# A two-layer decoder on one core: recurrent gates as columns, and a written-out step order

## Chip, cores and metric

The kernel runs on one core of one Trainium2 chip. The metric is the device time in microseconds of one execution, the median of three runs. One further execution was recorded by the hardware profiler; all rows below come from it.

## What is computed

The input x has 4 batches of 256 positions with 128 features. Six residual blocks follow one another, each on a layer norm of x: causal self-attention with 16 heads of 8 (attention 0), cross-attention to 64 context rows (attention 1), a feed-forward block with one expert per group of tokens, a recurrent block (the one changed), self- and cross-attention together (4 and 5), and a mixture of 8 experts. The recurrent block, an mLSTM, is in the reference:

```python
def step(carry, inp):
    C, n, m = carry
    q_t, k_t, v_t, zi_t, zf_t, o_t = inp
    m_t = jnp.maximum(zf_t + m, zi_t)
    i_p = jnp.exp(zi_t - m_t)
    f_p = jnp.exp(zf_t + m - m_t)
    C_t = f_p[:, None, None] * C + i_p[:, None, None] * (v_t[:, :, None] * k_t[:, None, :])
    n_t = f_p[:, None] * n + i_p[:, None] * k_t
    Cq = jnp.einsum('bij,bj->bi', C_t, q_t)
    denom = jnp.maximum(jnp.abs(jnp.sum(n_t * q_t, axis=-1, keepdims=True)), 1.0)
    h = o_t * Cq / denom
    return ((C_t, n_t, m_t), h)
```

Both kernels compute it without the loop. With cumf the running sum of the gate zf, a = zi - cumf, and g the running maximum of a, position t takes from position s <= t the weight exp(a_s - g_t) times the product of k_s and q_t.

## The kernel before

The work is cut into 555 steps; a name such as sc.4.2.1 is the kind, the stage, the batch and the chunk. Each step has parts on TensorE (P), ScalarE (A), VectorE (D) and GpSimd (G). Every engine goes through one common list, ORDER, and does its own part of each step, waiting on semaphores for the parts of others; so an engine never does a later step while it waits for an earlier one. `the_order()` makes ORDER from the lengths of the parts written in `the_steps()`, with a length of the way to the end and a table of advances AHEAD by kind and pair of batches. The same function gives each step a PSUM bank (two narrow, two wide) and a slot in each pool of buffers. Batches go in pairs, 0 and 2 ahead of 1 and 3, because the experts work on pairs.

The kinds that matter here: `lna`, `lnb` (norm: statistics and power on GpSimd, then the scaling); `presets0`, `presets1`, `presets4` (fills on GpSimd); `ropea`, `ropeb` (query and key norms and rotation, last part on GpSimd); `kcx` (four copies of the context keys, each with the rows of other heads masked out, `kcm`, L807 on GpSimd; planned at 5.0 us); `sc`, `pv` (scores with exponential, L922, in attentions 0 and 4 with a causal mask on GpSimd, L815; then the product with the values); `mxs`, `mxc`, `mxe` (row maxima of the scores, L1207 and L1194); `p3a`, `p3b` (recurrent q, k, v, output gate), `rows` (gates), `ml.b.0` to `ml.b.3` (weights, values, transpose, output projection); `ws`, `w2s` (splitting of expert weights in halves); `ga` to `gd` (gate of the experts); `xs`, `mup`, `hs`, `mdown` (the experts, L1722 and L1735).

In the recurrent block before, the two gates are a 65th output row of q and of k. VectorE adds their biases (L1254) and step `rows` runs on that one partition: scan for the sum, subtraction, scan for the maximum, sign change (L1270, L1271, L1272, L1274). Step ml.b.0 spreads the two rows over a 128x384 block by products with a row of ones (L1669, L1670) and adds a mask of -1e30 by another product (L1671); L1672 makes the products of k and q. ScalarE takes the exponential (L965) and VectorE multiplies (L1280).

Of the kernel before, what the change touches and what calls it, by code (L numbers as in the profile page):

```python
# [13 lines left out]
P = 128  # L41
# [29 lines left out]
CST = columns(("ident", P), ("causal_nat", P), ("causal_tr", P), ("rowmask", 4),  # L71
              ("iota", NE), ("cos", 2 * HD), ("sin", 2 * HD))
WA = columns(("qkv", 192), ("wo0", P))
WB = columns(("wq1", P), ("wo1", P), ("attn_w", P), ("next_w", P), ("wqi3", DH + 1),
             ("wkf3", DH + 1), ("wvo3", 2 * DH), ("wk4", P), ("wq4", P), ("wv4", P),
# [8 lines left out]

class Uses:

# [26 lines left out]

class Slots:


# [12 lines left out]

# [3 lines left out]

        return self.at[holder][2]

# [7 lines left out]

# [4 lines left out]

def the_steps():


# [10 lines left out]

# [7 lines left out]

# [20 lines left out]

# [19 lines left out]

# [25 lines left out]

# [14 lines left out]
    for b in every:  # L255
# [6 lines left out]

# [3 lines left out]
        add(("rows", b), [("p3a", b)], ("D", 2.0))  # L266
        add(("ml", b, 0), [("rows", b)], ("P", 2.3), ("A", 0.5), ("D", 0.6))
# [8 lines left out]

# [12 lines left out]

# [7 lines left out]


# [21 lines left out]


STEPS, TAKE, GIVE = the_steps()

LOADED = {"lna0": 4.2, "kck": 7.5, "kcv": 7.5, "casts": 3.7, "presets0": 3.7}
HOP = 0.25


# [3 lines left out]
              "p3a": 2, "p3b": 2, "q4": 1, "k4": 1, "tk4": 1, "qc4": 1, "v4": 1, "ga": 1, "gc": 1,  # L331
              "gd": 1, "mdown": 1, "sc": 1, "mxc": 1, "mxs": 1, "fup": 1, "mup": 2}


def fills(step):

# [16 lines left out]

# [4 lines left out]


def table_of(step):  # L360

    return TABLES.get("sc" if step[0] == "sc" else kind_of(step))


def pair_of(step):

    if step[0] in ("kck", "kcv", "kct", "kcx", "ws", "w2s", "casts", "presets0"):
# [8 lines left out]
    return b % 2  # L376


def the_order():


    after = {s: [] for s in STEPS}
    for s, (deps, _, behind) in STEPS.items():
        for dep in deps + behind:
            after[dep].append(s)
    way = {}

    def to_end(s):
        if s not in way:
            own = sum(t + HOP for _, t in STEPS[s][1])  # L390
            way[s] = max((to_end(n) + (own if s in STEPS[n][0] else 0) for n in after[s]), default=own)
        return way[s]

    for s in reversed(list(STEPS)):
        to_end(s)
    left = {s: len(deps) + len(behind) for s, (deps, _, behind) in STEPS.items()}
    ends = {}
    free = dict.fromkeys("PADG", 0.0)

    released = {pool: [0.0] * n for pool, n in HELD.items()}  # L400
    banks = [0.0] * BANKS
    at = {}
    rank = {s: PULL * way[s] + AHEAD.get(kind_of(s), (0, 0))[pair_of(s)] for s in STEPS}
    ready = [s for s in STEPS if not left[s]]
    order = []
    table = None

    def choice(times, allowed, t, narrow=0):

        best = None  # L410
        for n in allowed:
            if times[n] is not None:
                when = max(times[n], t)
                if best is None or when < best[1] - PREFER * (best[0] < narrow <= n):
                    best = n, when
        return best

    while ready:
        best = None
        for s in ready:  # L420
            t = max((ends[dep] for dep in STEPS[s][0]), default=LOADED.get(kind_of(s), 0.0))
            slots = []
            for pool, holder in TAKE.get(s, ()):
                found = choice(released[pool], range(HELD[pool]), t)
                if found is None:
                    break
                slots.append(found[0])
                t = found[1]
            else:
                if fills(s):  # L430
                    found = choice(banks, range(NARROW, BANKS) if wide(s) else range(BANKS), t, NARROW)
                    if found is None:
                        continue
                    bank, t = found
# [1395 lines left out]
```

## Time and profile before

| | us |
|---|---|
| median of 3 runs (lowest, highest) | 411.26 (409.95, 411.87) |
| time of the profiled execution | 413.93 |
| its span, first to last instruction | 412.2 |
| TensorE busy | 333.0 |
| VectorE busy | 299.7 |
| ScalarE busy | 234.1 |
| GpSimd busy | 130.5 |

The span is what the rows cover; the device time of the same execution lies a little above it. TensorE's mean granted clock is 0.846 of full speed. PE is TensorE, PEld its weight loads, DVE VectorE, ACT ScalarE, POOL GpSimd. Busy times do not add up to a span, since the engines work beside one another.

### The profile page before, as it was taken

What the parts mean: (1) busy time and instruction counts of PE and PEld (TensorE: products, weight loads), DVE (VectorE), ACT (ScalarE), POOL (GpSimd) and SP (SyncE); (2) the same over time, 40 slices, a digit from 0 to 9 for tenths busy, and PEclk for the clock granted to TensorE, in tenths of its full rate; (3) what the DMA queues carried; (4) which work ended last, traced back from release to release, by engine and by line L of the source; (5) the groups of instructions that cost most, each with busy time, mean ns of one, the idle gap of its engine ahead of it and who ended that gap; (6) DMA issues with size and microseconds to landing.
All of it is one profiled execution on the core that took longest, in us unless ns stands there. A gap on an engine that the chain in (4) does not pass through costs nothing.

```text
span 412.2 us, 8585 instructions
## 1 busy us (share of the span) xinstructions
PE 333.0 (81%) x3064; PEld 217.4 (53%) x3064; DVE 299.7 (73%) x750; ACT 234.1 (57%) x378; POOL 130.5 (32%) x202
## 2 busy tenths in 40 slices
PE   1653969968888895786889996769978998999994
PEld 1531335635587573643456554445534776777773
DVE  5983155879877749899983569997884777866664
ACT  1444788576645323142543564245596787878882
POOL 5888548633224913300311420005115012000000
PEclk9975689999999955598585589865898999999999
DMA  7910000000005320000000000000000000000000
GB/s 215 420 51 1 2 2 2 2 1 2 2 2 205 115 90 0 1 2 2 0 2 1 2 2 0 2 1 2 2 2 2 2 2 1 2 27 2 2 2 27
DMA packets 4188, 12.33 MB, mean 30 GB/s; under 512 B 490, under 2 KB 2802, under 8 KB 3122
## 3 DMA queue, kind: packets, MB, share of 16 engines
q1 hardware_dynamic: 4146, 11.77, 7.9%
q8 instruction: 26, 0.43, 0.4%
q14 instruction: 16, 0.13, 0.1%
HBM read 11.24 MB, written 0.52 MB: 29 GB/s over the span
## 4 chain that ended last, share of the span: by engine, by line
PE 41%; DVE 16%; issue 5%; ACT 4%; POOL 1%; DVEq 0%; ACTq 0%; POOLq 0%
PE double L1722 9%; PE single L1735 9%; PE single L1403 4%; DVE mx L1207 3%; PE single L1395 3%; PE outs L1496 3%; PE double L1609 2%; ACT hid L1001 2%; PE outs L1504 2%; PE double L1605 1%; DVE xn L1079 1%; PE double L1446 1%; DVE mxc L1194 1%; PE double L1669 1%; PE double L1672 1%
## 5 line engine op out<-in xcount | busy, mean ns | idle before, releaser
L922 ACT ACTIVATE region_p<-double 128x1024 f32<-128x1024 f32 x64 | 63.4, 1032 | 20.8 <-PE double L1446 10.9
L815 POOL TENSOR_SCALAR_AFFINE_SELECT region_p<-region_p 128x512 f32<-128x512 f32 (+1 forms) x48 | 38.5, 802 | 82.2 <-ACT region_p L922 80.4
L1366 DVE TENSOR_TENSOR tmp<-hid,tmp 128x1024 f16<-128x1024 f32 x32 | 39.5, 1233 | 23.1 <-ACT tmp L1011 22.7
L1001 ACT ACTIVATE hid<-double,b1s 128x512 f32<-128x512 f32 x64 | 40.2, 679 | 17.1 <-PE double L1722 17.1
L1735 PE MATMUL single<-w,tmp 128*128 128x128 f16 x768 | 45.5, 219 | 2.7 <-issue 2.1
L1735 PEld LDWEIGHTS single<-w,tmp 128*128 128x128 f16 x768 | 43.7, 98 | 7.1 <-issue 4.3
L1722 PE MATMUL double<-xnT,w 128*128 128x512 f16 x168 | 39.4, 379 | 0.4 <-ACT hid L1001 0.4
L1079 DVE TENSOR_SCALAR xn<-x,mv,rstd 128x128 f32<-128x128 f32 x64 | 28.1, 491 | 13.1 <-POOL rstd L773 8.6
L765 POOL TENSOR_SCALAR rstd<-mv 128x2 f32<-128x2 f32 x24 | 7.3, 305 | 92.1 <-DVE mv L1071 91.2
L1011 ACT ACTIVATE tmp<-hid 128x1024 f16<-128x1024 f32 x32 | 33.8, 1057 | 1.7
L1207 DVE TENSOR_REDUCE mx<-double 128x4 f32<-128x1024 f32 (+1 forms) x24 | 29.4, 1226 | 3.0 <-PE double L1609 2.1
L1496 PE MATMUL outs<-region_p,vst 128*32 128x256 f32 x256 | 27.7, 527 | 0.0
L1722 PEld LDWEIGHTS double<-xnT,w 128*128 128x128 f16 x168 | 15.6, 98 | 16.8 <-issue 1.0
L807 POOL TENSOR_SCALAR kcm<-kcT,cst 128x1024 f16<-128x1024 f16 x8 | 23.0, 2881 | 1.7 <-DVE kcT L1137 1.0
L1403 PE MATMUL single<-wb,xnT 128*128 128x128 f32 (+1 forms) x96 | 19.4, 341 | 4.9 <-ACT xnT L872 1.9
L1395 PE MATMUL single<-ident,qn 128*128 128x128 f16 x136 | 13.4, 252 | 10.4 <-POOL kn L799 5.7
L1395 PE MATMUL single<-cst,xn 128*128 128x128 f32 x38 | 9.0, 337 | 15.5 <-DVE xn L1079 13.7
L1403 PEld LDWEIGHTS single<-wb,xnT 128*128 128x128 f32 x96 | 16.6, 247 | 8.9 <-issue 8.5
L1194 DVE TENSOR_REDUCE mxc<-double 128x16 f32<-128x1024 f32 x16 | 19.6, 1224 | 1.2 <-PE double L1588 0.8
L1375 DVE SCALAR_TENSOR_TENSOR x<-single,comb,x 128x128 f32<-128x128 f32 x64 | 18.0, 344 | 3.3 <-PE single L1735 3.2
L1395 PEld LDWEIGHTS single<-ident,qn 128*128 128x128 f16 x136 | 10.6, 115 | 14.3 <-issue 13.6
L878 ACT ACTIVATE qkT<-single 128x512 f16<-128x512 f16 x14 | 8.4, 598 | 15.6 <-PE single L1395 15.5
(260 smaller groups left out, 690.7 us busy)
## 6 DMA issues: line engine op xcount, KB each, us to landing
w<-in_w1a SPq DMA_DIRECT2D x2, 1024.0 KB, 10.8
w<-in_w2a SPq DMA_DIRECT2D x2, 1024.0 KB, 12.7
w<-in_w1b SPq DMA_DIRECT2D x2, 1024.0 KB, 5.0
w<-in_w2b SPq DMA_DIRECT2D x2, 1024.0 KB, 7.5
row<-in_row SPq DMA_DIRECT2D x1, 800.0 KB, 6.8
wb<-in_wb SPq DMA_DIRECT2D x1, 709.0 KB, 8.0
x<-in_x SPq DMA_DIRECT2D x4, 128.0 KB, 2.9
out<-x SPq DMA_DIRECT2D x4, 128.0 KB, 1.9
```

The costliest lines, as they stand in the source:

```text
L815: then(g.affine_select(out=v, in_=v, compare_op=ALU.is_ge, fill=0.0, base=0, pattern=[[0, n], [1, P]], channel_multiplier=-1), "prob_masked")
L922: a.activation(probs[:, slot("prob", key), :], psum(step), ACT.Exp, scale=SCALE).then_inc(psum_done[PSUM.slot(step)], 1)
L1001: a.activation(hid0[:, slot("hid0", (h, e, n)), cols], psum(step)[:, cols], ACT.Relu, bias=b1s[:, c:c + 1]).then_inc(psum_done[PSUM.slot(s ...
L1011: a.activation(dst.rearrange("p c n -> p (c n)"), hid0[:, slot("hid0", (h, e, n)), :], ACT.Copy).then_inc(sem("hidden_high"), 1)
L1079: ins = v.tensor_scalar(xn[:, dst, t, :], x[:, t, :], mv[:, h, t, 0:1], rstd[:, h, n, t:t + 1], ALU.subtract, ALU.mult)
L1207: gives(step, v.tensor_reduce(dst, psum(step).rearrange("p (r g k) -> p r g k", r=2, k=k), X, ALU.max))
L1366: then(v.tensor_tensor(hid[:, 1].rearrange("p c n -> p (c n)"), hid0[:, slot("hid0", (h, e, n)), :], hid[:, 0].rearrange("p c n -> p (c n) ...
L1395: ins = nc.tensor.transpose(dst[:, n * P:(n + 1) * P], blk, identity)
L1403: ins = mm(dst[:, i * n:(i + 1) * n], l, rhs, start=True, stop=True)
L1496: ins = mm(dst[rows_of(m), J * T:(J + 1) * T], vals(2 * J + m // 2, 2 * jj + m % 2, 0), pr[:, m * T:(m + 1) * T], start=jj == 0, stop=False)
L1722: ins = mm(two(dst[:, cc * 512:(cc + 1) * 512]), w1s[e][:, ws, c * P:(c + 1) * P], xs[:, h, x_part], start=k == 0, stop=k == 2)
L1735: ins = mm(dst[:, i * P:(i + 1) * P], hid1[:, w, part_h, c, i * P:(i + 1) * P], w2s[e][:, part_w, c, :], start=c == k == 0, stop=c == HC - ...
```

## The change

The gates become two more columns of the product of x with the v and output-gate weights, so they stand with positions on the partitions. The running sum is a product with a triangle of ones (and, for the second tile, one with a full block of ones over the first). A product of the column, broadcast, with the identity puts the row a on all 128 partitions; VectorE scans its maximum there, starting each partition from its own value; ScalarE's exponential takes a as its bias and a scale of -1; GpSimd sets the part above the diagonal to 0. The constant causal_tr and the row of ones go; the triangle and the block of ones join the weights in wb, and gate_bias is loaded to all partitions.

The order of the steps is now a written list, `ORDER_OF_STEPS`; a function `places()` only goes through it and gives each step the bank and the slots that are free first. A table LENGTHS replaces the lengths of the parts of most kinds; it has no entry for kcx, presets0, presets1 and presets4.

```diff
-        add(("rows", b), [("p3a", b)], ("D", 2.0))
-        add(("ml", b, 0), [("rows", b)], ("P", 2.3), ("A", 0.5), ("D", 0.6))
+        add(("rows", b), [("p3b", b)], ("P", 0.5), ("D", 0.1))
+        add(("ml", b, 0), [("rows", b)], ("P", 1.1), ("D", 0.6), ("A", 0.7), ("G", 0.5), ("D", 0.6))
...
 tensor:
-                    for n, w in enumerate(("wqi3", "wkf3")):
-                        ins = mm(dst[0:DH + 1, n * T:(n + 1) * T], W(w), xnT[:, 1, toks(b)],
+                    for n, w in enumerate(("wq3", "wk3")):
+                        ins = mm(dst[0:DH, n * T:(n + 1) * T], W(w), xnT[:, 1, toks(b)],
...
+                elif kind == "rows":
+                    pe.wait_ge(sem("gates_ready"), count(("p3b",), ("p3b", b)))
+                    dst, z = take(step), gates3[:, slot("mlstm", b), :, 1]
+                    mm(dst[:, 0:1], W("running"), z[:, 0:1], start=True, stop=True)
+                    mm(dst[:, 1:2], W("all_before"), z[:, 0:1], start=True, stop=False)
+                    mm(dst[:, 1:2], W("running"), z[:, 1:2], start=False, stop=True).then_inc(psum_full, 1)
                 elif kind == "ml" and step[2] == 0:
+                    for i in range(2):
+                        mm(dst[:, i * P:(i + 1) * P], inputs3[:, w, i:i + 1].to_broadcast([P, P]), ident,
+                           start=True, stop=True)
                     for kt, (at, n) in enumerate(((0, T), (T, P))):
-                        o, ts = dst[:, at:at + n], slice(T - n, T)
-                        mm(o, rowa[:, w, kt * P:(kt + 1) * P], one_row[:, 0:n], start=True, stop=False)
-                        mm(o, one_row[:, 0:P], rowg[:, w, ts], start=False, stop=False)
-                        mm(o[:, 0:P], identb[:, :], causal_tr[:, :], start=False, stop=True)
                         ins = mm(dst[:, 512 + at:512 + at + n], kT3[:, w, kt * P:(kt + 1) * P],
...
 vector:
-                    zi, zf = zif[w][:, 0:T], zif[w][:, T:2 * T]
-                    then(v.tensor_tensor_scan(cumf, one_row, zf, 0.0, ALU.mult, ALU.add))
-                    then(v.tensor_tensor(rowa[:, w, :], zi, cumf, ALU.subtract))
-                    then(v.tensor_tensor_scan(cumf, rowa[:, w, :], rowa[:, w, :], -3.0e38,
-                                              ALU.max, ALU.max))
-                    then(v.tensor_scalar(rowg[:, w, :], cumf, -1.0, None, ALU.mult), "rows_ready")
+                    gives(step, v.tensor_tensor(inputs3[:, w, :], gates3[:, w, :, 0], psum(step)[:, 0:2],
+                                                ALU.subtract))
                 elif kind == "ml" and step[2] == 0:
+                    a = psum(step)[:, 0:T]
+                    then(v.tensor_tensor_scan(highest[:, w, 0:T], a, inputs3[:, w, 0:1].to_broadcast([P, T]),
+                                              -3.0e38, ALU.max, ALU.max))
+                    then(v.tensor_scalar(highest[:, w, T:T + P], highest[:, w, P:T],
+                                         inputs3[:, w, 1:2], None, ALU.max), "scan_ready", wait=False)
+                    dve.wait_ge(sem("decay_masked"), 2 * recurrent(0, step))
                     gives(step, v.tensor_tensor(weight[:, w, :], decay[:, w, :],
...
 scalar:
-                    then(a.activation(decay[:, slot("mlstm", step[1]), :], psum(step)[:, 0:384],
-                                      ACT.Exp), "decay_ready")
+                    for i, (at, n) in enumerate(((0, T), (T, P))):
+                        ins = a.activation(decay[:, w, at:at + n], highest[:, w, at:at + n], ACT.Exp,
+                                           bias=inputs3[:, w, i:i + 1], scale=-1.0)
...
 gpsimd:
+                elif kind == "ml" and step[2] == 0:
+                    pool.wait_ge(sem("decay_ready"), recurrent(0, step))
+                    for i in range(2):
+                        o = decay[:, slot("mlstm", step[1]), i * T:i * T + P]
+                        then(g.affine_select(out=o, in_=o, compare_op=ALU.is_ge, fill=0.0, base=0,
+                                             pattern=[[1, P]], channel_multiplier=-1), "decay_masked")
```

The list begins and, around the recurrent block, goes:

```
lna.0.2 lna.0.0 lna.0.3 lna.0.1 presets0.0 lnb.0.2 lnb.0.0 casts.0 tr.0.0 lnb.0.3 kck.1 presets1.0
tr.0.2 qkv.0 kct.1 lnb.0.1 ropea.0 qkv.2 ropeb.0 tr.0.1 tr.0.3 qkv.1 ropea.2 qkv.3 ropeb.2 tq0.0.0
tq0.0.1 ropea.1 sc.0.0.0 kcv.1 sc.0.0.1 sc.0.0.2 sc.0.0.3 pv.0.0.0 tq0.2.0 tq0.2.1 ropeb.1 pv.0.0.1
sc.0.0.4 sc.0.2.0 pv.0.0.2 sc.0.0.5 ropea.3 pv.0.0.3 kcx.1 pv.0.0.4 pv.0.2.0 sc.0.2.1 pv.0.0.5
...
presets4.2 ml.2.2 ml.2.3 qc4.0 tk4.0 tr3.3 lna.4.2 v4.0 q4.0 ml.1.0 lnb.4.2 p3a.3 tq.5.0 tq.4.0
ml.1.1 tr.4.2 p3b.3 mxs.0.0 ml.1.2 mxs.0.1 mxs.0.2 mxs.0.3 mxs.0.4 kcx.4 mxs.0.5 rows.3 presets4.3
mxe.4.0 mxc.5.0.0 k4.2 tqm.4.0 ml.3.0 mxc.5.0.1 ml.1.3 tk4.2 q4.2 sc.4.0.0 sc.4.0.1 lna.4.1 qc4.2
sc.4.0.2 lnb.4.1 tq.4.2 pv.4.0.0 sc.4.0.3 mxe.5.0 mxs.2.0 ml.3.1 sc.4.0.4 tqm.5.0 pv.4.0.1 mxs.2.1
```

Before, the corresponding pieces of the order are:

```
... lnb.0.3 tr.0.3 ropeb.0 ropea.2 kct.1 kcx.1 qkv.1 qkv.3 ropeb.2 tq0.0.0 tq0.0.1 ropea.1 sc.0.0.0 ...
... fup.3 lnb.3.2 kct.4 kcx.4 fdown.2 tr3.0 tr3.2 p3a.0 p3b.0 rows.0 p3a.2 p3b.2 rows.2 fdown.3 ml.0.0 ...
... mxs.0.5 mxc.5.0.1 tq.4.2 mxe.4.0 mxs.2.0 mxs.2.1 tqm.4.0 mxs.2.2 mxs.2.3 mxs.2.4 mxs.2.5 mxe.4.2 ...
```

In the new list the transpose of the last batch's last norm, tr.6.3, stands behind mdown.0.5; before it stood behind mdown.0.3.

## Rows read from the trace of the kernel before

**Rows 1.** The page: totals, then busy tenths and clock in 40 slices.
```profile
span 412.2 us, 8585 instructions
PE 333.0 (81%) x3064; PEld 217.4 (53%) x3064; DVE 299.7 (73%) x750; ACT 234.1 (57%) x378; POOL 130.5 (32%) x202
...
PE   1653969968888895786889996769978998999994
...
PEclk9975689999999955598585589865898999999999
```

**Rows 2.** Table by stretches; the column names are its first line.
```profile
core 0: us, PE busy (x) PEld busy (x) DVE busy (x) ACT busy (x) POOL busy (x), PEclk, DMA share, GB/s
...
180.00:195.00 15.00, 10.59 (x86) 5.59 (x84) 14.12 (x22) 4.47 (x9) 0.00 (x0) 0.89 0.00 1
195.00:210.00 15.00, 12.54 (x91) 6.89 (x92) 14.18 (x25) 7.91 (x12) 4.55 (x6) 0.66 0.00 0
...
225.00:240.00 15.00, 15.00 (x144) 8.29 (x148) 6.35 (x19) 9.97 (x14) 5.54 (x7) 0.50 0.00 1
...
255.00:270.00 15.00, 10.06 (x80) 5.83 (x81) 14.08 (x34) 4.28 (x8) 1.66 (x3) 0.82 0.01 2
```

**Rows 3.** Timeline of GpSimd, 15 to 62 us: start, length, line, operation.
```profile
23.66 11.80 POOL L807 TENSOR_SCALAR kcm<-kcT,cst 128x1024 f16<-128x1024 f16 x4 [0.99 <-DVE kcT L1137]
...
37.91 1.48 POOL L815 TENSOR_SCALAR_AFFINE_SELECT region_p<-region_p 128x512 f32<-128x512 f32 x2
...
47.48 0.64 POOL L815 TENSOR_SCALAR_AFFINE_SELECT region_p<-region_p 128x512 f32<-128x512 f32 x1 [0.81 <-ACT region_p L922]
```

**Rows 4.** Timeline of VectorE, start of the kernel.
```profile
37.94 0.96 DVE L1099 TENSOR_TENSOR tmp<-tmp 128x320 f32<-128x320 f32 x1 [6.80 <-POOL kn L799]
```

**Rows 5.** Timeline of VectorE, 132 to 232 us: gates of the first batches.
```profile
136.18 0.88 DVE L1254 TENSOR_SCALAR tmp<-single,gate_bias 1x256 f32<-1x256 f32 x2 [1.70 <-ACT tmp L872]
...
137.99 0.69 DVE L1270 TENSOR_TENSOR_SCAN tmp<-one_row,tmp 1x256 f32<-1x256 f32 x1
...
139.88 0.28 DVE L1274 TENSOR_SCALAR tmp<-tmp 1x256 f32<-1x256 f32 x1
...
143.18 1.49 DVE L1272 TENSOR_TENSOR_SCAN tmp<-tmp 1x256 f32<-1x256 f32 x1
```

**Rows 6.** Timeline of TensorE, 132 to 262 us.
```profile
140.22 0.69 PE L1669 MATMUL double<-one_row,tmp 1*128 1x256 f32 x2 [0.54 <-DVE tmp L1274]
...
141.43 0.70 PE L1672 MATMUL double<-tmp 64*128 64x256 f32 x2
...
170.99 0.63 PE L1395 MATMUL double<-cst,xn 128*128 128x128 f32 x2
...
220.17 1.22 PE L1669 MATMUL double<-one_row,tmp 1*128 1x256 f32 x2
...
222.39 1.22 PE L1672 MATMUL double<-tmp 64*128 64x256 f32 x2
223.54 0.79 PE L1669 MATMUL double<-one_row,tmp 1*128 1x128 f32 x2
...
229.14 0.69 PE L1682 MATMUL single<-tmp 128*128 128x65 f32 x2
```

**Rows 7.** Groups by line and form, 120 to 230 us: busy us, mean ns, idle before.
```profile
L922 ACT ACTIVATE region_p<-double 128x1024 f32<-128x1024 f32 x10 | 10.0, 1026 | 6.8 <-PE double L1446 6.6
L1207 DVE TENSOR_REDUCE mx<-double 128x4 f32<-128x1024 f32 x8 | 9.8, 1226 | 0.4
...
L815 POOL TENSOR_SCALAR_AFFINE_SELECT region_p<-region_p 128x512 f32<-128x512 f32 x6 | 4.0, 667 | 33.9 <-ACT region_p L922 33.8
...
L965 ACT ACTIVATE tmp<-double 128x384 f32<-128x384 f32 x4 | 2.0, 492 | 14.0 <-PE double L1672 14.0
...
L1163 DVE TENSOR_TENSOR x<-x,single 128x256 f32<-128x256 f32 x2 | 0.8, 418 | 0.3 <-DVE x L1246 0.3
...
L1293 DVE TENSOR_TENSOR tmp<-tmp,double 128x2 f32<-128x2 f32 x2 | 0.3, 158 | 0.1
```

More of the change, by code:

```diff
@@ L357, in kind_of @@
     return f"{step[0]}{step[1]}" if step[0] in staged else step[0]
+STEPS = {s: (after, measured(s, parts), behind) for s, (after, parts, behind) in STEPS.items()}
 def table_of(step):
@@ L365, in pair_of @@
 def pair_of(step):
-    if step[0] in ("kck", "kcv", "kct", "kcx", "ws", "w2s", "casts", "presets0"):
+    if step[0] in ("kck", "kcv", "kct", "kcx", "ws", "w2s", "casts", "presets0", "presets1"):
         return 0
@@ L375, in pair_of @@
         b = step[2]
[L376 to L398, printed above, removed]
+    return b
@@ L400, in the_order, with places @@
+def places():
+    order = [tuple(int(part) if part.isdigit() else part for part in name.split("."))
+             for name in ORDER_OF_STEPS.split()]
+    assert len(order) == len(STEPS) and set(order) == set(STEPS)
+    ends, at, table = {}, {}, None
+    free = dict.fromkeys("PADGS", 0.0)
     released = {pool: [0.0] * n for pool, n in HELD.items()}
     banks = [0.0] * BANKS
-    at = {}
-    rank = {s: PULL * way[s] + AHEAD.get(kind_of(s), (0, 0))[pair_of(s)] for s in STEPS}
-    ready = [s for s in STEPS if not left[s]]
@@ L405, in the_order @@
[L405 to L434, printed above, removed]
-                    slots.append(bank)
-                t = max(t + HOP, free[STEPS[s][1][0][0]])
-                key = t - rank[s]
-                if table_of(s) not in (None, table):
-                    key += SWITCH
-                if best is None or key < best[0]:
-                    best = (key, s, t, slots)
-        assert best is not None, "the steps hold each other up"
-        _, s, t, slots = best
-        ready.remove(s)
-        order.append(s)
-        for (pool, holder), n in zip(TAKE.get(s, ()), slots):
-            at[pool, holder] = n
-            released[pool][n] = None
@@ new lines, in earliest @@
+    def earliest(times, allowed, t):
+        open_ = [(max(times[n], t), n) for n in allowed if times[n] is not None]
+        assert open_, "the steps hold each other up"
+        when, n = min(open_)
+        return n, when
+    for s in order:
+        after, parts, behind = STEPS[s]
+        assert all(d in ends for d in after + behind), s
+        t = max([LOADED.get(kind_of(s), 0.0)] + [ends[d] for d in after])
+        for pool, holder in TAKE.get(s, ()):
+            at[pool, holder], t = earliest(released[pool], range(HELD[pool]), t)
+        for pool, holder in TAKE.get(s, ()):
+            released[pool][at[pool, holder]] = None
@@ L449, in the_order @@
         if fills(s):
-            at["psum", s] = slots[-1]
-        for n, (engine, dur) in enumerate(STEPS[s][1]):
+            at["psum", s], t = earliest(banks, range(NARROW if wide(s) else 0, BANKS), t)
+        for n, (engine, dur) in enumerate(parts):
             t = max(t, free[engine])
@@ L456, in the_order @@
             t = free[engine] = t + dur
+            t += HOPS[engine]
             if fills(s) and n == reading_part(s):
-                banks[slots[-1]] = t
-            t += HOP
-        ends[s] = t - HOP
+                banks[at["psum", s]] = t
+        ends[s] = t
         for pool, holder in GIVE.get(s, ()):
-            released[pool][at[pool, holder]] = ends[s]
-        for n in after[s]:
-            left[n] -= 1
-            if not left[n]:
-                ready.append(n)
-    return order, at, max(ends.values())
@@ L701, in biased, with recurrent @@
                        if s[0] == "lnb" and s[1] in (1, 3, 4))
+        def recurrent(n, step):
+            return sum(1 for s in ORDER[:INDEX[step] + 1] if s[0] == "ml" and s[2] == n)
         two = lambda ap: ap.rearrange("p (i n) -> p i n", i=2)
```

129 lines of the change are left out of this document (83 added, 46 removed), and 36 rows, old and new, of tables (AHEAD, LENGTHS).

## Prediction

> **What bounds the kernel now.** I read the page first [rows 1]: a span of 412.2 us, TensorE busy 333 us (81%) and VectorE 300 us (73%), no engine full. The line of tenths shows where TensorE idles: the first four slices (to 41 us), and several sixes to eights between 155 and 330 us; from 350 us it is at nines to the end. The clock line shows fives, the half level of 1.2 GHz, in the same regions. Then the table by stretches of 15 us [rows 2], where the reader is to see two regimes that take turns. In 180:195 and 195:210 VectorE is full (14.1 and 14.2 of 15) and TensorE idles 4.4 and 2.5 us; in 225:240 TensorE is full at clock 0.50 and VectorE does 6.35 us; in 255:270 VectorE is full again (14.1) with TensorE idle 4.9 us. From 350 us TensorE alone bounds (the experts). So work taken off VectorE pays only in the first kind of stretch, work taken off TensorE in the second.
>
> Early on the timeline of GpSimd [rows 3] shows the context mask (step kcx.1, L807) from 23.66 to 35.46 us, and the first causal mask of attention 0 only at 37.91. VectorE idles 6.8 us behind the same engine [rows 4].
>
> The recurrent gates stand in [rows 5]: for one batch VectorE adds the biases (0.88 us) and then makes four operations on a single partition, from 137.99 to 140.16. TensorE then builds the 384 exponents with products of one row [rows 6].
>
> **Change, part 1: the gates.** Removed from VectorE for each of four batches: 0.88 + 2.17 = 3.05 us [rows 5]. Added: the gate add (128x4) and the subtraction (128x2), 0.16 each by the small operation in [rows 7]; the scan, with the 256 columns of the old one at 137.99 (0.69 us); and a maximum over 128 columns, at most the 0.28 of the sign change of 256 at 139.88. No row shows a scan on 128 partitions or from PSUM. Below, the two cost 0.9 us; above, half as much again as the rows, 1.5. I take 1.0, since one row of 256 columns (0.88 for two, [rows 5]) and 128 rows of 256 (0.42, [rows 7]) cost VectorE the same. Sum added 1.3 us; saved 1.7 us a batch, 6.9 us in all (5 to 7). The cast of causal_tr and the set of one_row go too, at a time when the weights are awaited: nothing.
>
> TensorE loses the six products of a batch: those over 256 columns from 220.17 to 222.39, and the second set, over 128, which by its L1669 (0.79 against 1.22) is 0.65 of that, 1.4: 3.6 us at the half clock [rows 6]; at the full one the first set is 140.22 to 141.43, 1.2 us, so 2.0 for both. It gains two 128x128 float32 products with the identity (two took 0.63 us at the half clock, [rows 6]) and three of one column with whole 128x128 weights. No row has one column: two of 65 columns took 0.69 us at the half clock [rows 6], so three cost at most 1.0; below, 0.5, about half of that, as the weights must still go in. I take 0.9. Net at the half clock -3.6 + 0.63 + 0.9 = -2.1 us a batch, at the full one about -1.1. The two more columns of vo and the one less of q and k: nothing.
>
> ScalarE does one exponential over 384 columns in 0.49 us [rows 7]; cut in two it costs between 0.49 and 0.98: +0.15. GpSimd gets two masks of 128x128: one of 512 columns takes 0.67 us [rows 7]; a quarter of it, 0.17, is the floor, 0.67 the ceiling; I take 0.35 each: +0.7 us a batch, where it is mostly idle. But both now stand on the path: VectorE, ScalarE, GpSimd, VectorE, in place of ScalarE, VectorE. Where nothing else is at hand that is 1.0 + 0.15 + 0.7 + two or three hand-overs (0.25 each, my estimate from the gaps between such rows), 2.5 us after the products; against it 0.88 + 2.17 - 0.3 = 2.7 us less ahead of them. For one batch alone a tie; what pays is the second batch behind it in the same engines. For the first two batches (136 to 151 us, all one chain, [rows 5, 6]) VectorE saves 3.4, and TensorE 3.2 at its half clock; I take -5 (0 to -7). For the other two VectorE has room, and TensorE's saving counts, 2.1 + 1.1: -3 (-1 to -4). Gates: -8 us.
>
> **Change, part 2: the order.** The step kinds are the same, 555 of them; only the sequence and the slots differ, and these follow.
> Start: all four first norms now come ahead of presets0, and kcx.1 moves from ahead of ropeb.2 to behind the masks of chunks 0.0.0 to 0.0.5 and 0.2.0. These seven masks start about 9 us earlier (the 11.8 us less what ropeb.2 and a table load still need, my estimate). But then the same 11.8 us lie ahead of mask number eight. In the old order the seventh mask is done at 48.1 us [rows 3]; in the new one seven are done at about 37 (the exponentials take 1.03 us each, [rows 7], from about 28), and the eighth starts at about 49, where the old one's stood as well. A stall moved, not removed: -0.5 us (-5 to +4). The new table of lengths has no entry for kcx, so the plan still counts it at 5.0 us.
> kcx.4 moves from the free time at 134 us to behind lnb.4.2, with mxc.5.0.0 soon needing it. Its cover is VectorE's queue between: six reductions of attention 4 at 1.23 us [rows 7] and about twenty smaller operations (ml.1.1, p3a.3, p3b.3, mxe.4.0), 5 us at some 0.25 each, 12.4 us against 11.8: costed at nothing; without that cover up to +6.8 us, what the plan has left out. Behind it on GpSimd wait presets4.3 and the masks of ml.3.0 and sc.4.0.
> Middle (175 to 296 us): mxs.2 and mxs.1 now alternate with score and value chunks instead of running as blocks, and ws.2 to ws.7 are spread. That puts VectorE's work of 180:210 beside TensorE's of 210:240. At best it fills the idle of the three VectorE-bound stretches, 4.4 + 2.5 + 4.9 = 11.8 us [rows 2]; in the worst case nothing, as each chain also waits on itself. I take -5 (0 to -12).
> End: the last norm's transpose now comes two experts later in the sequence, so these fill the gaps that the 7 and the two 8s in the last tenths show [rows 1], some 5 us: -1.5 (0 to -4).
> Order: -7 us.
>
> Sum on the profiled execution: 412.2 - 8 - 7 = 397.2 us span; its own time was 413.93, which lies 1.7 above its span and 2.7 above the median of the runs, 411.26. So 411.26 - 15 = **396.3 us**. Adding the ends would give -28 to +8; they will not all fall one way.
>
> One thing could stretch VectorE beside kcx.4. In [rows 5] a scan takes 1.49 us beside the L807 of GpSimd, where the one at 137.99 took 0.69: 0.8 us lost. Some ten operations of ml.1.1, p3b.3 and mxe.4.0 and an expert split fall beside kcx.4 in the new order; if half of them lost as much, the cover of kcx.4 would still hold, but VectorE's own queue would be 4 us longer where it bounds. That is the second half of rival B. The Trainium skill, page "SBUF — State Buffer", section "SBUF: two separate sides", says that a VectorE operation with two SBUF inputs and a GpSimd operation that reads SBUF exclude each other for a whole instruction. By that rule the trace's stretched scan is a case of it, and up to 2.9 us could go each time; by the row it was 0.8.
>
> **Rivals.**
> A, the forecast: both parts pay, 389 to 400 us; chance 0.48.
> B, the gates pay and kcx.4 takes the order's share back: it runs late against its cover (3 us of the possible 6.8) and stretches VectorE (4 us). For it: a planned 5.0 us that takes 11.8 [rows 3]. Against: its cover, as counted, just holds. 411.3 - 8 - 7 + 7 = 403 us; chance 0.20.
> C, the order pays in full: idle 11.8 and the end 3, with fewer half-clock stretches: 411.3 - 8 - 15 = 388, or a little less; for it 225:240 with TensorE full at 0.50 and VectorE idle; chance 0.15.
> D, slower, by TensorE's clock. With work spread thin TensorE never fills; in [rows 2] it has 0.50 to 0.66 wherever VectorE leads or has just led, save 180:195. The clocks of [rows 2] (0.89, 0.66, 0.50, 0.82) say that 44% of such time passes at the full level, of the 121 us from 175 to 296 some 53, and TensorE is busy in 80% of it, 42 us. At half a product takes 1.22 us where it takes 0.69 at full [rows 6], so up to +30 us, of which 11 go into idle time: +19. With two thirds of it: +12.5 - 8 = +4.5, 416 us. It decides once over 22 of the 53 us fall to the half level. Against: shorter total work and fewer blocks. Chance 0.09.
> E, the change does not do what it says: the longer path of ml.0 eats what it saves, and the order gives nothing, 411 us; chance 0.05. The remaining 0.03 lies below 384.
>
> **Numbers.** A, B, C and what lies below make faster by over 0.5% 0.86; E is within 0.5%, 0.05; D is slower, 0.09. Half a per cent is about what a measurement of this kernel can tell from no change. The range takes in A, B and most of C: 385 to 408 us; the forecast's own is 389 to 400.
>
> **What would show it.** The gates: four scans of 128x256 at about 0.7 us and no L1254 or one-partition rows; ml.0's exponent products at 0.6 us; VectorE's total near 293, TensorE's below 330. The start: kcm at about 37 us with the first causal mask near 29. The middle: no 15 us stretch with TensorE full and VectorE under 7. The forecast is wrong if mxc.5.0.0 waits for kcm, if the clock's fives grow, or if the scan on 128 partitions takes more than 1 us.

## The result, and the profile after

The kernel with the change takes 380.22 us, the median of ten executions (379.21 to 383.2), beside 410.89 us (406.8 to 414.71) for the kernel before on the same chip. The ratio is 0.929, with a 95% interval of 0.925 to 0.933. So the change takes off some 30 us where 15 were forecast, and the time lies below the range given. The profiled execution took 379.15 us, with a mean granted clock of 0.903 where it had been 0.846. Ratios and intervals, here and below, leave out executions more than 1.5% above the fastest of their kernel and medians do not, so the two can differ by a few us.

The page of the kernel after, the lines that answer to [rows 1]:

```profile
span 377.3 us, 8587 instructions
PE 307.3 (81%) x3064; PEld 206.0 (55%) x3064; DVE 284.7 (75%) x741; ACT 233.2 (62%) x380; POOL 132.7 (35%) x209
...
PE   0756539988879995796779878878989998999993
...
PEclk9995857998999996669586999999999999999999
```

The span is TensorE's busy time and its idle time, 333.0 + 79.2 us before and 307.3 + 70.0 after. So 25.7 us of the 34.9 are busy time of TensorE that became shorter, with as many instructions (3064), and 9.2 us are idle time. Behind the 22nd slice (208 us) the clock line has nothing but nines, where [rows 1] have, behind their 20th (206 us), three fives, a six and five eights.

Stretches of the kernel after, with the columns of [rows 2] and for the same times:

```profile
180.00:195.00 15.00, 11.02 (x74) 8.12 (x70) 11.37 (x22) 4.51 (x8) 7.48 (x10) 0.73 0.01 1
195.00:210.00 15.00, 13.80 (x140) 7.08 (x139) 13.47 (x30) 7.88 (x12) 5.97 (x9) 0.67 0.01 1
...
225.00:240.00 15.00, 12.23 (x169) 7.27 (x162) 14.17 (x32) 8.99 (x14) 4.06 (x7) 1.00 0.01 2
...
255.00:270.00 15.00, 13.62 (x163) 7.19 (x157) 14.00 (x51) 11.26 (x20) 3.11 (x5) 1.00 0.00 1
```

From 195 us on the two regimes that took turns are gone. VectorE is near full in 225:240, where it did 6.35 us, and TensorE does 12.2 and 13.6 us beside it at the full clock.

VectorE of the kernel after, by time (start, length, line), answering to [rows 5]; the last two rows come from later parts of the same timeline:

```profile
137.83 0.16 DVE L1104 TENSOR_TENSOR tmp<-double,gate_bias 128x4 f32<-128x4 f32 x1
...
139.50 0.16 DVE L1113 TENSOR_TENSOR tmp<-tmp,single 128x2 f32<-128x2 f32 x1
...
141.38 0.69 DVE L1119 TENSOR_TENSOR_SCAN tmp<-double,tmp 128x256 f32<-128x256 f32 x1
142.10 0.29 DVE L1121 TENSOR_SCALAR tmp<-tmp 128x128 f32<-128x128 f32 x1
144.11 0.56 DVE L1124 TENSOR_TENSOR tmp<-tmp,double 128x384 f32<-128x384 f32 x1 [1.72 <-POOL tmp L706]
...
183.99 0.98 DVE L1062 CAST qn<-mx 128x32 f16<-128x32 f32 x1
...
193.82 0.42 DVE L1010 TENSOR_TENSOR x<-x,single 128x256 f32<-128x256 f32 x1
```

Here the reader is to see a gate that costs VectorE 0.16 + 0.16 + 0.69 + 0.29 = 1.30 us, and at 144.11 the wait for the path over ScalarE and GpSimd. The row at 193.82 closes the recurrent block of batch 1 (ml.1.3). Its counterpart before is this row of VectorE's timeline:

```profile
234.87 0.42 DVE L1163 TENSOR_TENSOR x<-x,single 128x256 f32<-128x256 f32 x1 [2.88 <-issue]
```

It comes 41 us earlier after the change, the largest shift among the rows that add to x. By the same kind of row, attention 0 ends for batch 3 at 86.6 before and 88.9 after, attention 1 at 114.0 and 114.9, attention 5 for batch 0 at 256.3 and 243.7, for batch 3 at 337.0 and 313.6. The gain begins with the feed-forward block of batches 1 and 3, whose last row on VectorE stands at 160.4 and 168.3 before and at 135.6 and 136.8 after; the recurrent block of batches 0 and 2 ends near where it did (158.5 and 161.1, then 152.5 and 162.2). Everything is won from 115 us on, and most of it through batches 1 and 3.

TensorE of the kernel after, as in [rows 6], at four places:

```profile
54.38 1.08 PE L1325 MATMUL outs<-region_p,vst 128*32 128x256 f32 x8 [6.31 <-POOL region_p L688]
...
138.05 0.38 PE L1488 MATMUL single<-tmp,wb 128*128 128x1 f32 x2 [0.45 <-DVE tmp L1104]
138.52 0.36 PE L1490 MATMUL single<-tmp,wb 128*128 128x1 f32 x2
...
184.98 1.01 PE L1416 MATMUL double<-kcm,qcT 128*128 128x256 f16 x4 [1.69 <-issue]
```

GpSimd, answering to [rows 3]; the last row is kcx.4:

```profile
32.16 0.73 POOL L688 TENSOR_SCALAR_AFFINE_SELECT region_p<-region_p 128x512 f32<-128x512 f32 x1 [2.90 <-ACT region_p L788]
...
41.65 11.97 POOL L681 TENSOR_SCALAR kcm<-kcT,cst 128x1024 f16<-128x1024 f16 x4
53.69 2.51 POOL L688 TENSOR_SCALAR_AFFINE_SELECT region_p<-region_p 128x512 f32<-128x512 f32 x3
...
173.20 11.68 POOL L681 TENSOR_SCALAR kcm<-kcT,cst 128x1024 f16<-128x1024 f16 x4
```

Groups of the kernel after by line and form over the whole span (busy us, mean ns, idle before), answering to [rows 7]:

```profile
L933 DVE TENSOR_SCALAR xn<-x,mv,rstd 128x128 f32<-128x128 f32 x64 | 22.2, 417 | 7.4 <-POOL rstd L652 4.8 <-POOL rstd L650 2.0
...
L1119 DVE TENSOR_TENSOR_SCAN tmp<-double,tmp 128x256 f32<-128x256 f32 x4 | 2.8, 691 | 1.1 <-PE double L1501 0.9
...
L706 POOL TENSOR_SCALAR_AFFINE_SELECT tmp<-tmp 128x128 f32<-128x128 f32 x8 | 2.4, 294 | 14.6 <-ACT tmp L831 14.3
...
L831 ACT ACTIVATE tmp<-tmp 128x256 f32<-128x256 f32 x4 | 2.0, 510 | 12.6 <-DVE tmp L1121 12.6
```

### The profile page after: what moved, and what is told of

It is laid out like the page before. It is cut to its first block, busy times and chain, and to the rows that moved or that the text cites. A ratio compares the mean times of both kernels' runs of the same rounds, so it can differ in the third digit from the quotient of the medians.

```text
span 377.3 us, 8587 instructions
## 1 busy us (share of the span) xinstructions
PE 307.3 (81%) x3064; PEld 206.0 (55%) x3064; DVE 284.7 (75%) x741; ACT 233.2 (62%) x380; POOL 132.7 (35%) x209
## 4 chain that ended last, share of the span: by engine, by line
PE 29%; DVE 19%; issue 4%; ACT 2%; POOL 0%; DVEq 0%; ACTq 0%; POOLq 0%
PE single L1563 11%; PE double L1550 10%; DVE mx L1053 6%; DVE mxc L1040 2%; PE single L1229 2%; PE single L1236 1%; DVE w L1184 1%; ACT hid L865 1%; PE outs L1325 1%; PE double L1276 1%; PE double L1436 1%; DVE y L998 1%; DVE xn L933 1%; PE double L1432 1%; DVE sums L992 1%
## 5 line engine op out<-in xcount | busy, mean ns | idle before, releaser
L788 ACT ACTIVATE region_p<-double 128x1024 f32<-128x1024 f32 x64 | 64.3, 1025 | 25.2 <-PE double L1269 10.2
L688 POOL TENSOR_SCALAR_AFFINE_SELECT region_p<-region_p 128x512 f32<-128x512 f32 (+1 forms) x48 | 39.8, 829 | 53.0 <-ACT region_p L788 51.4
L1325 PE MATMUL outs<-region_p,vst 128*32 128x256 f32 x256 | 22.8, 435 | 6.7 <-POOL region_p L688 6.7
L933 DVE TENSOR_SCALAR xn<-x,mv,rstd 128x128 f32<-128x128 f32 x64 | 22.2, 417 | 7.4 <-POOL rstd L652 4.8
L681 POOL TENSOR_SCALAR kcm<-kcT,cst 128x1024 f16<-128x1024 f16 x8 | 23.1, 2885 | 0.8
L1236 PE MATMUL single<-wb,xnT 128*128 128x128 f32 (+2 forms) x104 | 19.0, 308 | 1.7 <-ACT kT L749 1.6
L1236 PEld LDWEIGHTS single<-wb,xnT 128*128 128x128 f32 x104 | 15.3, 210 | 5.5 <-issue 5.0
L1010 DVE TENSOR_TENSOR x<-x,single 128x256 f32<-128x256 f32 x15 | 6.3, 421 | 15.8 <-PE single L1236 13.9
L1269 PE MATMUL double<-qkT 32*128 32x512 f16 x48 | 10.8, 468 | 7.7 <-ACT region_p L788 4.6
## 6 DMA issues: line engine op xcount, KB each, us to landing
w<-in_w1a SPq DMA_DIRECT2D x2, 1024.0 KB, 12.2
```

The costliest lines, as they stand in the source:

```text
L688: then(g.affine_select(out=v, in_=v, compare_op=ALU.is_ge, fill=0.0, base=0, pattern=[[0, n], [1, P]], channel_multiplier=-1), "prob_masked")
L788: a.activation(probs[:, slot("prob", key), :], psum(step), ACT.Exp, scale=SCALE).then_inc(psum_done[PSUM.slot(step)], 1)
L933: ins = v.tensor_scalar(xn[:, dst, t, :], x[:, t, :], mv[:, h, t, 0:1], rstd[:, h, n, t:t + 1], ALU.subtract, ALU.mult)
L1236: ins = mm(dst[:, i * n:(i + 1) * n], l, rhs, start=True, stop=True)
L1325: ins = mm(dst[rows_of(m), J * T:(J + 1) * T], vals(2 * J + m // 2, 2 * jj + m % 2, 0), pr[:, m * T:(m + 1) * T], start=jj == 0, stop=False)
```

## The experiments

Every run was taken beside the kernel before on the same chip (medians 411.4 to 412.8 us there); ratios are to it, with 95% intervals. Two orders occur, `old` (the list that the kernel before goes through) and `new`. A run that mixes them takes one up to a step and the remaining steps in the sequence of the other. The diffs are shortened: the lists stand under these two names.

### Which part

The gates alone, in the old order:

```diff
-ORDER_OF_STEPS = new
+ORDER_OF_STEPS = old
```

> The new gates with the step order of the kernel before. Theory 1 (the order is the cause, the gates are worth what was forecast): about -8 us against the kernel before, 403 us, VectorE's total near 285 us, and the clock as uneven as before (mean near 0.85). Rival theory 2 (the gates' shorter chain is the cause of most of the -31 us): 392 us or less.

Measured: 410.62 us (407.92 to 411.4), ratio 0.994 (0.987 to 1.001). VectorE is busy 291.0 us and TensorE 323.4, 8.7 and 9.6 less than before: the work went, the time hardly did, and less than either expectation had. This run also takes its banks and slots from `places()`, so whatever these are worth is within its 2 us.

The order alone, with the old gates (their four steps keep the old parts, and the slots are given anew):

```diff
-        add(("rows", b), [("p3b", b)], ("P", 0.5), ("D", 0.1))
+        add(("rows", b), [("p3a", b)], ("D", 2.1))
```

> The old gates (one partition, products of one row) with the new order. Theory 1: most of the gain stays, 386 to 391 us, and TensorE's clock is at the full level from about 215 us on. Rival theory 2: 400 us or more.

Measured: 398.87 us (397.87 to 399.33), ratio 0.966 (0.960 to 0.973), 14 us, between the two expectations. TensorE is busy 322.4 us with the same products as before, 10.6 less. The two add up to 16.4 us by their ratios; together they give 29.3. Some 13 us come only when both are made. What the old gates do in the new order is seen on TensorE's timeline of this run, and on VectorE's:

```profile
143.76 1.22 PE L1672 MATMUL double<-one_row,tmp 1*128 1x256 f32 x2 [5.96 <-DVE tmp L1277]
...
154.29 1.22 PE L1672 MATMUL double<-one_row,tmp 1*128 1x256 f32 x2 [2.16 <-DVE tmp L1277]
```

```profile
149.98 0.56 DVE L1283 TENSOR_TENSOR tmp<-tmp,double 128x384 f32<-128x384 f32 x1 [4.79 <-ACT tmp L968]
...
151.72 0.68 DVE L1273 TENSOR_TENSOR_SCAN tmp<-one_row,tmp 1x256 f32<-1x256 f32 x1
```

The exponents' products start at 143.76, behind a wait of 6 us for the one-partition operations, and at half the clock; the new gates have their scan going at 141.38. The second batch shows why the order matters here. The old order has rows.2 ahead of ml.0.0, the new one behind it. So VectorE first waits 4.8 us for the exponential of ml.0.0 (149.98), and the one-partition operations of rows.2 come only then, all ahead of the second batch's products at 154.29. The new gates have a single subtraction of 0.16 us at that place. By the rows that add to x, the recurrent block of batch 0 ends at 162.3 us with the old gates in the new order and at 152.5 with the new ones, that of batch 3 at 237.1 and 216.9. In the old order the gates move these two rows by 1.8 and 5.2 us only (158.5 to 156.7, 241.5 to 236.3).

Then the gates' cost put back into the new kernel, on one engine, the other, and both:

```diff
+                    for time in range(3):
                         then(v.tensor_tensor_scan(highest[:, w, 0:T], a, inputs3[:, w, 0:1].to_broadcast([P, T]),
```

> The new kernel with the scan of ml.0 made three times (+1.4 us of VectorE a batch, 5.5 us in all). Both repeats together cost 13.6 us. Theory A1 (the stretch is one chain, each us on either engine counts once): 385 to 387 us. Theory A2 (the clock, which falls when TensorE waits, makes VectorE's time cost double): 389 us or more.

```diff
-                    for i in range(2):
+                    for i in 4 * [0, 1]:
                         mm(dst[:, i * P:(i + 1) * P], inputs3[:, w, i:i + 1].to_broadcast([P, P]), ident,
```

> The new kernel with the products with the identity in ml.0 made four times (+1.9 us of TensorE a batch at the half clock, +1.1 at the full one). Theory A1: 385 to 388 us. Theory A2: 384 us or less, since TensorE's work keeps its own clock up.

> The new kernel with the removed work put back as repeats in ml.0: the products with the identity four times (about +1.9 us of TensorE a batch at the half clock) and the scan three times (+1.4 us of VectorE a batch). Nothing else changes. Theory A (each us of the gates' work costs several, by waits and by the clock): 393 us or more, as with the old gates in this order (398.9). Theory B (what costs is not the amount of work but that the old gates' steps stand on engines and in places for which this order was not made): 382 to 389 us.

Measured: 387.42 us with the scans (ratio 0.950, 0.940 to 0.961), 387.05 with the products (0.951, 0.939 to 0.963), 393.86 with both (0.958, 0.951 to 0.965). Beside 380.22 these are +7.2, +6.8 and +13.6 us. By the ratios, whose intervals span 6 to 10 us here, they are +9, +9 and +12. The scans add 2 x 0.69 = 1.4 us a batch, 5.5 in all, so each us put back costs one or a little more. The medians of the two add up to that of the pair, as if VectorE and TensorE took turns on one chain there; by the ratios the pair costs less than the sum, so how far one hides behind the other is not settled.

### Where in the order

The old order up to the end of attention 1, then the new one, with the new gates:

```diff
+ORDER_OF_STEPS = old[:upto("op.1.3")] + [s for s in new if s not in old[:upto("op.1.3")]]
```

> New gates; the old order through op.1.3 (attentions 0 and 1 of all batches, to about 114 us), then the new one. Both traces reach that point within 1 us of each other. Forecast of the start (a stall moved, not removed): within 3 us of the new kernel, 378 to 383 us. Rival (the start sets up the rest): 386 us or more.

Measured: 380.65 us (378.33 to 383.02), ratio 0.927 (0.920 to 0.933): the new kernel's time. The new start is worth nothing that this can tell.

The opposite: the new order through nxb.3 (ahead of the recurrent block), through ml.3.2 (near its end), and through mup.0.0.0 (the first expert), then the old one:

```diff
+ORDER_OF_STEPS = new[:upto(cut)] + [s for s in old if s not in new[:upto(cut)]]
```

> New gates; the new order through step nxb.3, the end of the feed-forward block of all four batches, and from there the remaining steps in their old sequence. In the trace of the new kernel the feed-forward of batches 1 and 3 ends 25 to 32 us earlier than before. Theory 3 (this early end is what lets the second pair fill the first one's gaps): 388 us or less. Rival (the mixing of maxima and score chunks later on is what counts): 398 us or more.

> New gates; the new order through ml.3.2, almost the end of the recurrent block of all batches, then the remaining steps in their old sequence. With the cut at nxb.3 it was 415 us, with the cut at the first expert 397. Theory: the recurrent stretch itself (its batches close together) gives the 17 us between them: 397 to 401. Rival: the mixing of maxima with score chunks after it gives them: 410 us or more.

> New gates; the new order up to the first expert product mup.0.0.0, then the remaining steps in their old sequence. Theory (the last 11 us of the gain come from the two experts that stand ahead of the last batch's end): 389 to 392 us. Rival (the end is bound by TensorE's work and its sequence is worth nothing): 380 to 383 us.

Measured: 415.5 us (ratio 1.008, 1.000 to 1.016), 406.96 (0.988, 0.984 to 0.992) and 396.53 (0.961, 0.954 to 0.968). And the old order through ml.3.3, and through mup.0.0.0, then the new one:

> New gates; the old order through ml.3.3 (end of the recurrent block), then the new one. The counterpart of the run that is new to there and old after it (407 us). Theory (what comes after the recurrent block is worth the larger share by itself): 386 to 392 us. Rival (only a matched start and end pay): 400 us or more.

> New gates; the old order to the first expert product, then the new one. Counterpart of new_to_experts (397 us, where the old end cost 16 us). Theory (the end counts by itself): 395 to 400 us. Rival (the old end was only a bad match for the new start, and each end goes with its start): 407 us or more.

Measured: 404.66 us (ratio 0.990, 0.980 to 1.000) and 409.3 (1.006, 1.000 to 1.012). The end of the feed-forward block of batches 1 and 3 some 25 us earlier, which new_to_nxb has too, is then not enough: with the old sequence behind it the time grows. Beside the new gates in the old order (410.62 us, ratio 0.994), the new head through ml.3.2 gives 3.7 us by the medians (2.6 by the ratios), the new tail behind ml.3.3 6.0 (1.6), the whole list 30.4 (27). The new tail needs the new head: with the old one, batch 1 leaves its recurrent block at 228.65 us and batch 3 at 235.04, as with the gates alone (230.00 and 236.27), 35 us and 18 us later than in the new kernel. Nor is the new head enough: new_to_rec has batch 1 out at 194.13 us, like the new kernel, and takes 406.96. The end alone (behind mup.0.0.0) gives 1.3 us by the medians and loses 5 by the ratios, with intervals that touch: small, and its sign open. The 16 us that new_to_experts is slower than the new kernel are then hardly the price of the end; they look like that of a seam: steps that the two lists place differently around the cut leave 265:285 thin, with TensorE busy 11.7 us of 20 and VectorE 12.9. The run new_to_rec has such a place too, 210:225, with TensorE busy 9.3 us of 15 and VectorE 9.5. So differences between cuts are not the prices of the parts between them.

Last, the new kernel with the score products of the row maxima as blocks again:

```diff
-... mxe.5.0 mxs.2.0 ml.3.1 sc.4.0.4 tqm.5.0 pv.4.0.1 mxs.2.1 sc.4.0.5 pv.4.0.2 ws.2 pv.4.0.3 tr.4.1 mxs.2.2 ...
+... mxe.5.0 mxs.2.0 mxs.2.1 mxs.2.2 mxs.2.3 mxs.2.4 mxs.2.5 ml.3.1 sc.4.0.4 tqm.5.0 pv.4.0.1 sc.4.0.5 ...
```

(mxs.1 and mxs.3 likewise.)

> The new kernel with one edit of the order: the six maxima steps of attention 4 of batches 2, 1 and 3 stand as blocks behind their first one, instead of between the score and value chunks. Theory (the alternation is what keeps both engines and the clock up): 388 us or more, VectorE-bound stretches and half-clock stretches are back between 205 and 285 us. Rival (the alternation is a detail; what the long search found is the distance between the chains of the batches): 384 us or less.

Measured: 391.79 us (391.37 to 395.77), ratio 0.965 (0.949 to 0.980), so 11.6 us of the gain (14.7 by the ratios) go with this one edit, which has no seam between two lists. Its stretches, with the columns of [rows 2]:

```profile
195.00:210.00 15.00, 12.90 (x92) 5.66 (x90) 14.10 (x26) 4.08 (x5) 3.96 (x6) 0.50 0.00 1
210.00:225.00 15.00, 13.88 (x172) 8.61 (x176) 10.33 (x30) 12.22 (x22) 2.36 (x3) 0.85 0.01 2
225.00:240.00 15.00, 11.74 (x99) 5.13 (x92) 12.41 (x23) 5.17 (x7) 4.04 (x7) 0.71 0.00 1
```

VectorE swings between 14.1 and 10.3 us again and the clock between 0.50 and 0.85. The whole middle, 195 to 290 us, in the kernel before:

```profile
195.00:290.00 95.00, 81.60 (x663) 47.72 (x664) 72.83 (x179) 45.67 (x72) 22.84 (x33) 0.69 0.00 1
```

in mx_blocks:

```profile
195.00:290.00 95.00, 81.93 (x822) 44.36 (x816) 78.69 (x189) 55.65 (x85) 24.93 (x35) 0.79 0.01 1
```

in new_to_rec:

```profile
195.00:290.00 95.00, 76.73 (x738) 43.36 (x738) 72.89 (x174) 49.60 (x76) 21.55 (x32) 0.76 0.01 1
```

and after:

```profile
195.00:290.00 95.00, 83.20 (x975) 49.13 (x975) 88.00 (x211) 68.33 (x102) 29.66 (x40) 0.95 0.01 2
```

TensorE is busy for 77 to 83 us in all four, but gets 663 instructions through before and 975 after. So busy time of TensorE at a varying clock is no measure of work done; the count, though the products are not all of one size, and VectorE's busy time (72.8 against 88.0) say more.

### Clock or overlap

If the clock were the cause, then keeping TensorE busy where VectorE leads should help the old kernel. The kernel before, with the score products of mxs and mxc made twice (mxs is shown):

```diff
-                    for n, B in enumerate(blocks):
+                    for time, n, B in [(q, n, B) for q in range(2) for n, B in enumerate(blocks)]:
```

> The kernel before with the score products of mxs and mxc made twice, same result: about 15 us more TensorE work, in stretches where VectorE's maxima bound and TensorE waits. Theory (the clock of TensorE is a cost of its own, and the idle time of these stretches is what lowers it): the clock row is at the full level from 177 to 212 us and longer, and the time is 411 us or less in spite of the work. Rival (work is what counts): 415 us or more.

Measured: 408.67 us (404.42 to 418.51), ratio 1.002 (0.995 to 1.008). The profiled execution took 418.51 us, so only its single stretches are read:

```profile
180.00:195.00 15.00, 11.73 (x138) 7.33 (x134) 14.17 (x22) 4.24 (x9) 0.00 (x0) 1.00 0.00 1
...
225.00:240.00 15.00, 15.00 (x114) 8.14 (x121) 5.32 (x16) 6.60 (x9) 4.14 (x6) 0.50 0.01 1
```

By the ratio the added products cost nothing, and the clock in 180:195 rose from 0.89 to 1.00, in 255:270 from 0.82 to 1.00. But 225:240, where TensorE bounds, stayed at 0.50, and nothing was gained. The run does not separate the two causes.

### The context mask

In the kernel after, stretch 45:60 holds TensorE to 8.3 us behind L681 and the masks after it:

```profile
45.00:60.00 15.00, 8.34 (x57) 3.93 (x58) 3.53 (x7) 6.39 (x10) 13.93 (x16) 0.50 0.00 1
```

So the context mask was moved to VectorE, at the same places in the order, in the new kernel and in the one before:

```diff
-                        then(g.tensor_scalar(kcm[:, r, :, :], kcT[:, :, :], rowmask[:, r:r + 1], None,
-                                             ALU.mult), "kcm_ready")
+                        then(v.tensor_scalar(kcm[:, r, :, :], kcT[:, :, :], rowmask[:, r:r + 1], None,
+                                             ALU.mult), "kcm_ready", wait=False)
```

> The new kernel with the masked context keys (kcx.1 and kcx.4, 11.8 us each on GpSimd) made by VectorE at the same places of the order. Theory (the stall was moved, not removed: TensorE is busy 0.6 us of 50 to 55 us behind kcm, and mxc.5.0.0 waits for it): 371 to 375 us. Rival (GpSimd is hidden): 379 us or more.

> The kernel before with kcx.1 and kcx.4 on VectorE at their old places. On the new kernel it gave 10 us. Theory (the stall of kcx.1 was moved by the new order, not removed): 399 to 404 us, the same 8 to 12 us as on the new kernel. Rival (the old place was the better or the worse one by several us): a gain of under 5 or over 15 us.

Measured: 370.5 us (370.33 to 377.43) in the new kernel, ratio 0.902 (0.894 to 0.910), 9.7 us faster than the change as made. In the kernel before 407.28 us (398.15 to 409.42) beside 411.38: 4 us where 8 to 12 were expected, and too scattered for an interval. The same stretch of the new kernel with the mask on VectorE:

```profile
45.00:60.00 15.00, 14.64 (x154) 7.97 (x154) 7.19 (x22) 13.84 (x20) 12.06 (x25) 0.89 0.01 2
```

and the mask itself on VectorE's timeline:

```profile
41.30 1.71 DVE L985 TENSOR_SCALAR kcm<-kcT,cst 128x1024 f16<-128x1024 f16 x4
```

TensorE does 154 instructions there in place of 57, and attention 0 ends 9.0 us earlier for batch 3, at 79.9 us. So 9.0 of the 9.7 us are there by the end of attention 0: nearly all of it is the stall around the eighth mask, which the prediction said would only be moved.

## Why the prediction was wrong

Two steps failed. The term of the middle was mis-sized: -5 us forecast, where undoing one part of it costs 12 to 15. And the gates' and the order's terms were added, each as priced in the old order, where the runs show 2 us for the gates alone, 14 for the order alone and 29 for both.

**Gates, the prices: right but for one.** Forecast for VectorE 1.3 us added a batch, measured 1.30; the scan on 128 partitions from PSUM takes 0.69 us, below the 1.0 taken for the two large operations (0.98 with the maximum). The three one-column products take 0.83 us at the full clock (138.05 to 138.88) and 1.27 at the half one (batch 3, 182.01 to 183.28), where the forecast had 0.9 and at most 1.0 at the half. ScalarE's two pieces take 0.80 us together against 0.64, GpSimd's two masks 0.66 against 0.70. With the gates alone VectorE lost 8.7 us against 6.9 (5 to 7) and TensorE 9.6 against 8.4, some of it by the clock (0.889 in that execution).

**Gates, their worth: wrong in both orders.** Forecast -8 us. In the old order they gave 2 (0.6 more to 5.6 less by the interval), in the new one 15 to 19, by the ratios or the medians of the order alone and the whole change. The step that failed is the adding of a gate term and an order term, each priced in the old order. There the prediction itself had seen one batch alone as "a tie"; for the second pair it let TensorE's saving count in full. In the new order the four maximum scans lie between 141 and 190 us, where the old order has them from 139 to 217 us, and the put-back runs show each us of the scans at full price or more there.

**The start: right in what it is worth, 3 to 5 us late in its times.** Masks began at 32.2 us (forecast 29), kcm at 41.65 (37) and the eighth mask at 53.69 (49), with TensorE idle 6.3 us behind it. A stall moved and not removed, worth -0.5 by forecast and nothing by old_start.

**kcx.4: its cover just missed.** It ran 173.20 to 184.88, and mxc.5.0.0 began at 184.98 with 1.7 us idle ahead of it. That was a sign named for the forecast being wrong, and it was met; the first part of rival B came true at under 2 us of its 3. The stretching of VectorE shows plainly on one operation, the cast at 183.99: 0.98 us, where the same cast took 0.24 in the other three batches. Rival B's 7 us of loss did not come. With the old gates in the new order kcx.4 ran later still, from 186.55 to 198.23.

**The middle: this is the term that was mis-sized.** Forecast -5 us (0 to -12), as filling of TensorE's idle time in three stretches. Measured: behind ml.3.2, the new sequence after the new head brings 406.96 down to 380.22, 27 us (24 by the ratios), where the forecast, the end included, had 6.5; some of the 27 is the seam of that run. The clean figure is that undoing the alternation alone costs 12 to 15. The forecast counted only idle time that could be filled. It left out the 6.35 us of VectorE in 225:240 [rows 2], the other half of the same swing: a stretch in which TensorE is full at half clock and VectorE idles for 8.6 us can be shortened too. And it missed that batches 1 and 3 leave the recurrent block 25 to 41 us earlier, which stands in the list, where ml.1.3 now comes ahead of sc.4.0.0. By old_to_rec and new_to_rec neither this nor the new tail pays much without the other; that the one makes the other possible is argued from them, not shown by a run of its own.

**The clock: rival C named it and priced it at "a little".** A share of the span at half level can be worked out from the mean clock c as 2 x (1 - c): 127 us before, 97 with the order alone, 90 with the gates alone, 94 in mx_blocks, 73 after. TensorE's busy time fell by 25.7 us, of which the gates explain at most the 9.6 that they took off in the old order; the other 16 fall on products that both kernels make, which fits the higher clock. Less time at half level is not enough by itself: the execution of the gates alone has 37 us less of it and is 6 us shorter (407.92 beside 413.93), and the kernel before itself, on the chip of that run, took 412.8 us at a mean clock of 0.874 and 410.0 at 0.848. Rival D's reading of [rows 2] was also off: of the three stretches where VectorE leads, 255:270 stood at 0.82 and 180:195 at 0.89, and only 195:210 at the half level for most of its time. Which part of the middle's gain the even clock would keep without the overlap stays open, since fill_before left it at 0.50 where TensorE bounds.

**The end: small, as forecast** (-1.5), its sign open: -1.3 or +5 by old_to_experts against gates_only. Of the signs named ahead, VectorE came to 284.7 us (forecast 293), TensorE to 307.3 (below 330), and no stretch is left with TensorE full and VectorE under 7. The ends of the single terms (with the +6.8 of kcx.4) add up to -32 and +10 us and not to the -28 and +8 stated; the measured -30.7 lies just inside, where every single term would have to stand near its best end, and they did not: the two terms that failed made the number.

## What to carry over

When a profile shows two engines taking turns as the bound, price a new order by the whole swing: the idle time of the one, the idle time of the other, and the clock that TensorE loses while it waits, and look in the list for the step (here ml.1.3) whose earlier end may make the mixing possible. Do not add the worth of a shorter step and of a new order: the same gates gave 2 us in one order and 15 to 19 in the other. For each step whose cost changes, look at what stands ahead of it on its engine in the new list (here ml.0.0 ahead of rows.2). And when a long operation on the slowest engine for it is only moved, try it on another engine: that gave another 10 us here, and some 4 in the kernel before.

## What the runs showed of the hardware

The scalar multiply of 128x1024 in f16 takes GpSimd 2.89 us (23.1 us for eight) and VectorE 0.48 us (eight in 3.4 us), a factor of 6. The Trainium skill, page "GPSIMD Engine Reference", section "4.1 Engine selection", puts elementwise work on VectorE; the trace agrees. It adds that GpSimd runs operations with one input at roughly line rate, and with this one the measurement differs.

An operation of VectorE can last until an operation of GpSimd beside it ends. In the kernel before, on VectorE:

```profile
6.81 3.91 DVE L1079 TENSOR_SCALAR xn<-x,mv,rstd 128x128 f32<-128x128 f32 x2 [0.73 <-POOL rstd L773]
```

and on GpSimd:

```profile
7.12 3.52 POOL L820 MEMSET vst<- 128x4096 f32 x1
```

Both end within 0.1 us (10.72 and 10.64), and one of the two scalings took 3.65 us where the median of the 64 is 0.34. The new order has all four norms ahead of that fill: L1079 had 28.1 us in sum before, its counterpart has 22.2 after. That is 5.9 of the 15 us that VectorE lost, and 22.4 already with the order alone. The cast at 183.99 in the kernel after ends at 184.97, as the last copy of kcm does at 184.88. The Trainium skill, page "SBUF — State Buffer", section "SBUF: two separate sides", calls the port pair that the two engines share an exclusive lock, held "for the whole instruction". It names the VectorE operations that need the pair: those in a two-port mode, and, against a GpSimd operation that reads SBUF, those with two SBUF inputs. That each of these two ends with its neighbour agrees; whether the scaling and the cast ran in such a mode no trace here shows.

A maximum scan over 256 columns takes 0.69 us on 128 partitions from PSUM, and on one partition from SBUF, in the kernel before,

```profile
139.16 0.68 DVE L1272 TENSOR_TENSOR_SCAN tmp<-tmp 1x256 f32<-1x256 f32 x1
```

so the spread over all partitions cost nothing. The 1.49 us of [rows 5] is this scan beside L807.
